# Layer 1 of an attention kernel: k and v as pairs of float16, and their products as three float16 matmuls

## What was changed

k and v are kept as two float16 tensors each, high and low. ScalarE writes the high part (ReLU for k), as it wrote the float32 tensor before; VectorE then reads the same PSUM slot and subtracts the high part to make the low part. The slot of these 128 stages is free when VectorE is done. k's store and load carry both parts, in the same number of bytes. Each product is the sum of high x high, high x low and low x high.

```diff
-        kT = [sb(f"k_relu_t{i}", [P, NB, P]) for i in range(2)]
-        kTl = [sb(f"k_relu_t_back{i}", [P, NB, P]) for i in range(2)]
-        vT = [sb(f"v_t{i}", [P, NB, VK]) for i in range(2)]
+        kT = [sb(f"k_relu_t{i}", [P, 2, N], FP16) for i in range(2)]
+        kTl = [sb(f"k_relu_t_back{i}", [P, 2, NB, P], FP16) for i in range(2)]
+        vT = [sb(f"v_t{i}", [P, 2, NB, VK], FP16) for i in range(2)]
...
+        def halved(key):
+
+            return key[0] in ("turn", "point") and key[1] % 3 != Q
+
+        def by_dve(key):
+            return key[0] in DVE_KINDS or halved(key)
...
-            if key[0] in DVE_KINDS:
+            if by_dve(key):
                 dve_no[key] = len(dve_no)
             else:
                 act_no[key] = len(act_no)
...
                 def store_k(half, j, b):
                     n = 16 * j + 8 * half + b
-                    pool.wait_ge(act_evac, act_no[("point", 3 * j, b) if half else ("turn", 3 * j, b)] + 1)
+                    pool.wait_ge(dve_evac, dve_no[("point", 3 * j, b) if half else ("turn", 3 * j, b)] + 1)
...
-                        if former[0] in DVE_KINDS:
+                        if by_dve(former):
                             pe.wait_ge(dve_evac, dve_no[former] + 1)
...
                 def products(half, j, b):
...
                     for i in range(NB):
-                        last = nc.tensor.matmul(ps_kv[:, 0:VK], kTl[n % 2][:, i, :], vT[b % 2][:, i, :],
-                                                start=(i == 0), stop=(i == NB - 1))
+                        for m, (kp, vp) in enumerate(((0, 0), (0, 1), (1, 0))):
+                            last = nc.tensor.matmul(ps_kv[:, 0:VK], kTl[n % 2][:, kp, i, :], vT[b % 2][:, vp, i, :],
+                                                    start=(i == 0 and m == 0), stop=(i == NB - 1 and m == 2))
...
-                    nc.scalar.activation(kT[n % 2][:].rearrange("p i c -> p (i c)"), flat(slot(key)[:]), ACT.Relu).then_inc(act_evac, 1)
+                    nc.scalar.activation(kT[n % 2][:, 0, :], flat(slot(key)[:]), ACT.Relu).then_inc(kv_high, 1)
...
+                def low_k(key, n):
+
+                    dve.wait_ge(kv_high, half_no[key] + 1)
+                    nc.vector.scalar_tensor_tensor(kT[n % 2][:, 1, :], flat(slot(key)[:]), 0.0, kT[n % 2][:, 0, :],
+                                                   ALU.max, ALU.subtract).then_inc(dve_evac, 1)
+
+                def low_v(key, n):
+
+                    dve.wait_ge(kv_high, half_no[key] + 1)
+                    nc.vector.tensor_tensor(vT[n % 2][:, 1, :, 0:P], flat(slot(key)[:]).rearrange("p (i c) -> p i c", c=P),
+                                            vT[n % 2][:, 0, :, 0:P], ALU.subtract).then_inc(dve_evac, 1)
...
-    io["k_scr"] = scratch("k_relu_t_scr", (2, CT, B, P, N))
+    io["k_scr"] = scratch("k_relu_t_scr", (2, CT, B, P, 2 * N), FP16)
```

More of the change, by code:

```diff
@@ L1060, in linear_attention @@
         kv_ready = sem("d_kv_ready")
+        kv_high = sem("d_kv_high")
         kv_masked = sem("d_kv_masked")
@@ L1098, in linear_attention @@
         DVE_KINDS = ("out", "back")
-        ring, act_no, dve_no, prod_no, out_no, back_no = {}, {}, {}, {}, {}, {}
+        def halved(key):
+            return key[0] in ("turn", "point") and key[1] % 3 != Q
+        def by_dve(key):
+            return key[0] in DVE_KINDS or halved(key)
+        ring, act_no, dve_no, prod_no, out_no, back_no, half_no = {}, {}, {}, {}, {}, {}, {}
         held = []
@@ L1110, in linear_attention @@
                 act_no[key] = len(act_no)
+            if halved(key):
+                half_no[key] = len(half_no)
             if key[0] == "out":
@@ L1131, in _ @@
                 for i in range(2):
-                    last = nc.gpsimd.memset(vT[i][:].rearrange("p a b -> p (a b)"), 1.0)
+                    nc.gpsimd.memset(vT[i][:, 0].rearrange("p a b -> p (a b)"), 1.0)
+                    last = nc.gpsimd.memset(vT[i][:, 1].rearrange("p a b -> p (a b)"), 0.0)
                 last.then_inc(cleared, 1)
@@ L1191, in load_k @@
                     sp.wait_ge(k_stored[kept % 2], 16 * (kept // 2 + 1))
-                    sp.dma_start(kTl[n % 2][:].rearrange("p i c -> p (i c)"), io["k_scr"][half, j, b]).then_inc(k_back[n % 2], 16)
+                    sp.dma_start(kTl[n % 2][:].rearrange("p a i c -> p (a i c)"), io["k_scr"][half, j, b]).then_inc(k_back[n % 2], 16)
                 def load_taps(m):
@@ L1327, in products @@
                     pe.wait_ge(k_back[n % 2], 16 * (n // 2 + 1))
-                    pe.wait_ge(act_evac, act_no[("point", 3 * j + 1, b) if half else ("turn", 3 * j + 1, b)] + 1)
+                    pe.wait_ge(dve_evac, dve_no[("point", 3 * j + 1, b) if half else ("turn", 3 * j + 1, b)] + 1)
                     if n > 0:
@@ L1408, in to_v @@
                         act.wait_ge(kv_ready, n - 1)
-                    nc.scalar.activation(vT[n % 2][:, :, 0:P], flat(slot(key)[:]).rearrange("p (i c) -> p i c", c=P),
-                                         ACT.Copy).then_inc(act_evac, 1)
+                    nc.scalar.activation(vT[n % 2][:, 0, :, 0:P], flat(slot(key)[:]).rearrange("p (i c) -> p i c", c=P),
+                                         ACT.Copy).then_inc(kv_high, 1)
                 def to_q(key, n):
@@ L1560, in _ @@
                                     point_blocks()
+                            elif key[0] == "turn" and key[1] % 3 == K:
+                                low_k(key, 16 * (key[1] // 3) + key[2])
+                            elif key[0] == "turn":
+                                low_v(key, prod_no["prod", 0, key[1] // 3, key[2]])
+                            elif key[0] == "point" and key[1] % 3 == K:
+                                low_k(key, 16 * (key[1] // 3) + 8 + key[2])
+                            elif key[0] == "point" and key[1] % 3 == V:
+                                low_v(key, prod_no["prod", 1, key[1] // 3, key[2]])
                             elif key[0] == "prod":
```

## What the kernel has to compute

```python
qkv = jnp.einsum('oc,bchw->bohw', w_qkv, x)                 # 1536 <- 512 channels
qkv_ms = jnp.concatenate([qkv, _aggreg(qkv, w_dw, w_pw)], axis=1)   # 5x5 depthwise, then 8x8 per group
# per head of 8 channels, N = 1024 pixels:
q = jax.nn.relu(qkv[:, :, :DIM]); k = jax.nn.relu(qkv[:, :, DIM:2 * DIM]); v = qkv[:, :, 2 * DIM:]
v1 = jnp.concatenate([v, jnp.ones_like(v[:, :, :1])], axis=2)
vk = jnp.einsum('bhdn,bhen->bhde', v1, k)                   # "the products"
out = jnp.einsum('bhde,bhen->bhdn', vk, q)
out = out[:, :, :-1] / (out[:, :, -1:] + EPS_ATT)
# then w_proj, batch norm, gamma and beta, and the residual
```

## Baseline

| | |
|---|---|
| time, median of 3 runs | 3819.6 us (3814.95 to 3820.2) |
| the profiled execution | 3817.63 us, span 3815.5 us |
| PE / DVE / ACT / POOL busy, whole span | 89% / 55% / 42% / 34% |
| PE busy in 2100 to 3300 us (layer 1, all but its ends) | 97.8 to 99.8 of each 100 us; granted clock 0.99 to 1.00 |
| DVE busy in the same stretch | 31 to 56 of each 100 us |
| L1332, the products, 128x144 float32, x1024 records (two for each matmul) | 138.3 us busy |
| L1529, low part from PSUM by DVE, 128x1024 float16 <- float32 | 1220 ns each |
| L1409 / L1402, v and k out of PSUM by ACT, 128x1024 | 1021 / 1022 ns each |
| L1332 waiting for the k that is read back | 7.5 us, 4 times |

### Its profile

The page is one execution under the profiler, slowest core; times in us unless marked ns, Lnnn a source line. Parts: engine busy times, 40 slices in busy tenths (PEclk is TensorE's granted clock), DMA queues, the critical chain, the costliest instruction groups (busy, mean ns, idle before and its releaser), DMA issues. The chain is left out here.

```text
span 3815.5 us, 72850 instructions
## 1 busy us (share of the span) xinstructions
PE 3389.0 (89%) x29386; PEld 2046.4 (54%) x29584; DVE 2083.9 (55%) x2904; ACT 1601.7 (42%) x1585; POOL 1308.6 (34%) x1061
## 2 busy tenths in 40 slices
PE   6999967788877888889879999999999999979995
PEld 3444423444444444445457766776677667754442
DVE  5666657787877888788213544264326432551123
ACT  4232316766766767667222333233323332321113
POOL 4010117888877888889200011001100110010001
PEclk9999988999999999999989999999999999989997
DMA  5333231112123121221577677767766776636697
GB/s 201 130 149 121 100 141 48 57 46 106 53 89 112 46 96 62 90 90 38 203 245 288 250 231 246 270 263 233 262 237 259 247 258 243 228 111 215 218 325 256
DMA packets 233707, 654.63 MB, mean 172 GB/s; under 512 B 23156, under 2 KB 111860, under 8 KB 205736
## 3 DMA queue, kind: packets, MB, share of 16 engines
q1 hardware_dynamic: 203440, 537.44, 40.8%
q0 software_dynamic: 29584, 112.21, 7.7%
q10 hardware_dynamic: 360, 0.37, 0.0%
HBM read 479.69 MB, written 169.86 MB: 170 GB/s over the span
## 5 line engine op out<-in xcount | busy, mean ns | idle before, releaser
L590 POOL TENSOR_TENSOR exp_lo<-exp 128x1024 bf16<-128x1024 f32 x512 | 1014.9, 2009 | 214.6 <-ACT exp L849 213.8
L904 DVE TENSOR_REDUCE max_parts<-ps_s 128x1 f32<-128x512 f32 x1024 | 655.5, 683 | 202.5 <-PE ps_s L684 179.9
L849 ACT ACTIVATE exp<-ps_x,score_scale 128x1024 f32<-128x1024 f32 x512 | 559.2, 1109 | 131.1 <-PE ps_x L706 122.8
L1271 PE MATMUL ps_x<-x_pair,w_qkv_high 128*128 128x512 f16 x1536 | 461.5, 382 | 33.6 <-ACT k_relu_t L1402 17.6
L1302 PE MATMUL ps_x<-rows_of_x,tap_band 64*64 64x256 f32 x7680 | 425.0, 378 | 0.9 <-issue 0.9
L684 PE MATMUL ps_s<-k_int,q_int 128*128 128x512 bf16 x915 | 323.5, 401 | 101.8 <-DVE max_parts L904 69.1
L1497 DVE STREAM_TRANSPOSE conv<-conv_of_x 128x1024 f32<-128x1024 f32 x96 | 184.9, 1927 | 396.6 <-ACT conv_of_x L1431 394.6
L1485 DVE STREAM_TRANSPOSE rows_of_x<-qkv 128x1024 f32<-128x1024 f32 x96 | 190.3, 1982 | 375.4 <-ACT qkv L1389 261.4
L706 PE MATMUL ps_x<-q_int,k_int 128*128 128x512 bf16 x935 | 299.5, 395 | 89.3 <-ACT x_high_stage L824 41.2
L1302 PEld LDWEIGHTS ps_x<-rows_of_x,tap_band 64*64 64x64 f32 x7680 | 310.2, 132 | 112.4 <-issue 2.8
L722 PE MATMUL ps_o<-v_int,exp 128*128 128x65 bf16 x4096 | 327.3, 196 | 41.0 <-DVE o_t L935 35.1
(11 more groups left out here) (159 smaller groups left out, 4979.7 us busy)
## 6 DMA issues: line engine op xcount, KB each, us to landing
x_pair<-x_high SPq DMA_DIRECT2D x96, 1024.0 KB, 5.0
x_pair<-x_low SPq DMA_DIRECT2D x96, 1024.0 KB, 8.2
tap_band<-tap_table_scr SPq DMA_DIRECT2D x384, 170.0 KB, 3.4
qk_scr<-qkv_stage SPq DMA_DIRECT2D x64, 512.0 KB, 2.6
k_relu_t_scr<-k_relu_t POOLq DMA_DIRECT2D x64, 512.0 KB, 7.2
k_relu_t_back<-k_relu_t_scr SPq DMA_DIRECT2D x64, 512.0 KB, 7.8
rows_of_x<-att_high_scr SPq DMA_DIRECT2D x32, 1024.0 KB, 5.9
rows_of_x<-att_low_scr SPq DMA_DIRECT2D x32, 1024.0 KB, 8.4
```

The source lines that it names most:

```text
L590: nc.gpsimd.tensor_tensor(ex_lo[j][:], ex[j][:], ex[j][:].bitcast(BF16)[:, 1::2], ALU.subtract).then_inc(lo_made, 1)
L849: nc.scalar.activation(ex[j][:], flat(xslot(b, key, first)[:]), ACT.Exp, scale=keep["score_scale"][:]).then_inc(x_evac, 1)
L904: nc.vector.tensor_reduce(part[h % 2][:, u // 2, u % 2:u % 2 + 1], ps_s[u % 2][:], AX.X, ALU.max).then_inc(s_max, 1)
L1271: last = nc.tensor.matmul(slot(key)[:, half, :], wt[u % 2][:, t, :], xt[m % 2][:, t, half * HALF:(half + 1) * HALF], start=(t == 0 and i = ...
```

## Measured

Run time stayed within half a per cent, down by 0.36%.

| | median | range | runs |
|---|---|---|---|
| before | 3817.8 us | 3811.3 to 3827.7 | 8 |
| changed | 3805.4 us | 3799.9 to 3808.8 | 8 |

The ratio is 0.9964, with a 95% interval of 0.9952 to 0.9975: 9.5 to 18 us faster, 14 us in the middle; the medians are 12.5 us apart. The profiled execution has a span of 3798.9 us.

The account below looks back on a forecast made before the run. TensorE bounds layer 1, busy over 97% of it. Terms: -15 + 3 + 3 + 1 = -8, with 1 us back from Q steps without a qkv, -9 us: 3810.5 us, 8 times in 10 between 3797 and 3819.

Parts of the forecast that it names:

- The term of kind V: Steps of kind V: 32 shorter products save 15 us, less about 3 us where a unit's last two await k read back.
- The pace of the float16 matmuls: Product stages: a 144-column float16 matmul takes about 61 ns, 24 of them 1.46 to 1.5 us, 0.48 us less per stage.
- The rival with 85 ns: Product stage: matmuls reloading weights run some 85 ns apart, stage 2.04 us, waits cost 8 us, about 3828 us; slower given 0.08.
- the possible gain: All 64 product stages: 0.48 us less for each, 31 us if all of it showed; half of it will not.
- the 32 product stages in units of kind Q: Steps of kind Q: products save nearly nothing, next qkv waits for the divide's slot; 1 us back from steps without a qkv.
- how much the divide held up the kernel before: Step of kind Q: divide ends at 2524.16, TensorE reached the qkv at about 2524.05 and began at 2524.21.
- The term of kind K: Steps of kind K: the turn back waits for the low part of k, 0.15 us in 21 steps, 3 us cost.
- The first unit: First unit: stores of k leave over 1 us later, while the queues are full, costing 1 us more.

## Review

### Why the prediction was right, and which of its terms were off

Forecast were 3810.5 us (3797 to 3819), 9 us less than the 3819.6 us at hand; measured are 3805.4 us against 3817.8 us, 9.5 to 18 us less. From the first qkv of layer 1 to the first matmul of the projection the two profiled executions differ by 9.2 us (1546.8 to 1537.6 us), which is the part of the program that the change touches. The other 7.4 us by which the two spans differ lie outside it, 2.3 us ahead of layer 1 and 5.1 us behind that first matmul; no line there was changed, and the profiled execution of one other kernel with the same projection took 339.1 us from its first to its last matmul, against 345.0 us before and 340.1 us changed. So they are spread between executions. Layer 1 itself began at 1878.2 to 1885.7 us in the six profiled kernels, whose code ahead of it is the same.

**The main cause.** Layer 1 works through 12 units of 128 channels, of kinds K, V and Q in turn, and a step is one of the 8 samples of a unit. A product stage is 16 float32 matmul records before and 24 float16 matmuls after, and takes 1.50 us instead of 1.96 us on TensorE, which was busy for 98.5% of the time between 2100 and 3300 us. (Each 100 us there hold 96.7 to 99.8 us of TensorE's work and 26 to 58 us of VectorE's, at a granted clock of 0.98 to 1.00 of the 2.4 GHz level, a little wider than the table before the change has it; the argument stands.) The shorter stage reaches the end time mostly in the steps where u is of kind V: each full one takes 9.39 us instead of 9.80 us. Six full steps in each of four units make 4 x 6 x 0.41 = 9.8 us, and the V units together went from 324.2 to 313.9 us. That the float16 products are the whole gain was shown from both sides: with them and without VectorE's low parts the kernel took 3805.5 us, the same as with both; with the low parts and float32 products it took 3817.1 us, no less than before (3817.8 us, and 3815.1 us beside it). The other changes of the steps, -1.8 us in the Q units and +1.3 us in the K units, nearly cancel.

**The term of kind V was too large.** The prediction put it at 12 us, 15 us less 3 us for the last two products of each unit, which wait for the k that is read back. The 24 full steps gave 9.8 us: the stage behind the products, the 8x8 mixing, starts the next one after 1.83 us instead of 1.78 us, so a step lost 0.41 us and not the stage's 0.46 us. The last two product stages of a V unit, with their waits, took 5.5 to 8.3 us before and 5.5 to 7.2 us after, and no gain can be read there.

**The pace of the float16 matmuls** was put at 61 ns, worked out from matmuls of 512 columns at 216 ns. 24 of them take 1.50 us, 62.5 ns each, with a weight load ahead of every one. The rival with 85 ns, and a time of 3828 us, did not happen. The Trainium skill, "TensorE: Matmul & The Clock Gate", section "Back-to-back issue gap", gives N / 2.4 + 2.5 ns as the isolated gap of two matmuls in the warm array, which is an estimate of 62.5 ns for 144 columns; by that rule, the trace agrees. The same section gives 81 ns for 128 columns in a stream of weight loads and matmuls, by which the stage would be 1.94 us at the least, an estimate too, and nothing would be saved; here the trace shows 62.5 ns with 144 columns, and the measurement decides.

**More than a third of the possible gain is lost to the divide.** The prediction said that the 32 product stages in units of kind Q save nearly nothing, since the next qkv needs the PSUM slot that VectorE's divide empties, and the divide stands behind a 2 us transpose that hangs on the qkv before. Of these 32, the 24 whose transposes back are followed by such a wait did save nothing, 24 x 0.46 = 11 us of the 29 us that 64 stages could give; four saved 0.46 us each (10.89 to 10.42 us, the first step of each Q unit, ahead of the first divide); and the last of each unit showed no gain. The full Q step is 11.98 us in both kernels, with a gap of 0.51 us ahead of the qkv after the change. That it was the divide was shown by putting it ahead of the transpose in VectorE's list: the changed kernel then took 3787.9 us (0.9931 of before, 0.9914 to 0.9947) and its Q step 11.30 us. The same swap without the change gave only 0.9982 (0.9973 to 0.9990) and 11.76 us. So the divide delayed the qkv by 0.22 us before the change and by 0.68 us after it, and the 0.46 us between them are what the stage lost.

The prediction had too small how much the divide held up the kernel before: it had TensorE reach the qkv at 2524.05 us and wait 0.16 us. The transposes ahead began at 2523.11 us, and in both kernels with the swap the qkv begins 0.87 us after them, so TensorE was there at 2523.98 us and waited 0.23 us. The swap showed 0.22 us in a step, and 0.88 us in the one where VectorE also splits the weights (12.64 to 11.76 us).

**VectorE's low parts are nearly free**, though they are 128 instructions of 1.21 us, some 155 us in all. Made beside float32 products, and read by nobody, they left the kernel at 1.0001 of before (0.9988 to 1.0014). With them left out, the changed kernel took 3805.5 us against 3805.4 us. They fill gaps: VectorE waited 5.81 us ahead of its transpose in a V step, and in a Q step the low part of v comes after the divide.

**The term of kind K was too large.** The prediction allowed 0.15 us in 21 steps, 3 us, for the transposes back, which wait until the low part of k is made. An ordinary K step is 10.61 us in both kernels. Only the step in which VectorE also splits the next unit's weights (0.68 us) grew, from 10.61 to 11.04 us, three times: 1.3 us. All engines' timeline of that step in the changed kernel:

```profile
2654.69 0.68 DVE L1491 TENSOR_TENSOR w_qkv_low<-w_qkv,w_qkv_high 128x512 f16<-128x512 f32 x1
...
2655.28 1.22 DVE L1515 SCALAR_TENSOR_TENSOR k_relu_t<-ps_x,k_relu_t 128x1024 f16<-128x1024 f32 x1
2655.69 0.65 PE L1358 MATMUL ps_y<-kv,q_relu 128*128 128x144 f32 x4
...
2656.56 1.09 PE L1367 MATMUL ps_x<-ident,att_t 128*128 128x128 f32 x8 [0.21 <-DVE k_relu_t L1515]
...
2657.49 0.59 PE L1283 MATMUL ps_x<-x_pair,w_qkv_high 128*128 128x512 f16 x2
```

The transposes start 0.87 us after the row ahead of them (2655.69 to 2656.56), where the same step before has 0.49 us (2661.33 to 2661.82), and take 0.93 instead of 0.87 us until the next qkv.

**The first unit** was to lose 1 us to later stores of k. It took 75.9 us instead of 78.9 us, but with float32 products and no low parts (the swap alone) it took 76.2 us, so the 3 us are spread. Its one long wait for a slot of k took 17.8 to 18.2 us in the three kernels with low parts and 16.3 to 17.6 us in the three without; that would fit the 1 us, but one profiled execution of each does not show it.

**The sum.** The steps sum to -9.8 (V), -1.8 (the first step of each Q unit) and +1.3 (K), -10.3 us, against the predicted -9 us. That it came so near is in part luck: 2 us too much gain in the V units stood against 2 us too much cost in the K units, 1 us for the first unit that cannot be read, and 1 us too little gain in the Q units. The -10.3 us lie inside 9.5 to 18 us. The middle of that interval, 14 us, is 3 to 4 us more, and no row accounts for it; part of it may be the eight executions of the kernel before, since 29 more of them, made at another time, had a median of 3815.1 us, 9.7 us above the changed kernel's. The kernel without low parts, whose steps sum to 1.3 us less than the changed kernel's, was 5 to 14 us faster than those 29, which holds -11.6 us as well.

### What to carry to other kernels

A shorter stage on the busiest engine is worth its saving only in the steps where TensorE does not then wait for another engine. Before pricing it, look at each kind of step for the release that comes last: here a delay of 0.2 us ahead of the qkv told that a second engine was already the later one, and 11 of 29 us (24 and 64 times 0.46) were gone. Read such a delay from starts: a row's duration reaches past the start of the next stage (1.04 us against 0.87 us here), so the gap that the profile shows, 0.51 us, is less than the 0.68 us that was lost. Moving the instruction that frees a buffer ahead of work that nobody waits for can be worth as much as the shorter stage: here that swap took 15 us out of the Q units.

### What the runs showed of the hardware

- Float16 matmuls of 144 columns, each with its own load of 128x128 weights, ran at one in 62.5 ns (24 in 1.50 us); float32 ones of the same shape took two records and 245 ns for a product (1.96 us for 8), so three float16 matmuls (187.5 ns) are cheaper than one float32 matmul.
- A step can lose less than its shorter stage, by what follows the stage. In the V steps the stage lost 0.46 us and the step 0.41 us: the float32 mixing stage behind the float16 products (16 records) took 1.83 us from its start to the next one's, instead of 1.78 us. Float32 transposes (8 records) behind the same products took 0.87 us either way, and with the swap in both kernels the Q step lost the full 0.46 us. Why the two differ is open.
- The low part by VectorE out of PSUM took 1.21 us, the same with a float16 second operand from SBUF (1211 ns) and with a float32 one (1209 ns).
